# Router logits of an attention + MoE kernel: transposed x as the moving operand, the router matrix as the stationary one

### Which function is being tuned?

```python
x = layernorm(x + linear_attention(x, Wq, Wk, Wv) @ Wo.T)       # x: (8, 2048, 1024)
logits = einsum('bsh,eh->bse', x, Wg)                           # 8 experts
Sm = swapaxes(softmax(logits, axis=-1), 1, 2)
G, I = top_k(Sm, 512)                                           # each expert picks 512 tokens
ex = take_along_axis(x[:, None], I[..., None], axis=2)
h1 = gelu(einsum('bekh,ehf->bekf', ex, W1) + b1)
out = G[..., None] * (einsum('bekf,efh->bekh', h1, W2) + b2)
x = layernorm(x + zeros_like(x).at[b, I].add(out))
```

### What was edited?

The logits of a whole group are computed in `lgx(g)`: the 128x9 block of `wgc` is stationary and x moves through, 512 tokens at a time, into nine rows of the PSUM bank `b7`. The part from the attention (`gws`, `ndtf`) is added in the first `ymm` of the group, also over 512 columns. ScalarE copies the nine rows to SBUF (`lcp`), TensorE transposes them in four steps of 128 tokens (`lgtr`) to where the logits stood before, and VectorE copies four chunks' logits at once. The arithmetic type stays fp32.

```diff
@@ -161,6 +161,7 @@
         wqk = rsl(6, 0, 1024).rearrange("p (j m) -> p j m", j=8)
         wkv = rsl(6, 1024, 2048).rearrange("p (j m) -> p j m", j=8)
         wo_f = rsf(6, 1024, 1536).rearrange("p (j m) -> p j m", j=8)
+        lgt = ring[0:9, 6, 2048:3072].bitcast(F32)
         ndtf = ring[0:64, 6, 3072:4096].bitcast(F32)
         junk = ohb[:, 8:16, :].rearrange("p a b -> p (a b)")
         ktf = ohb[:, 0:8, :].rearrange("p a b -> p (a b)").bitcast(F32)
@@ -247,6 +248,9 @@
         s_gw = sem("s_gw")
         s_ge = sem("s_ge")
         s_y = sem("s_y")
+        s_lx = sem("s_lx")
+        s_lc = sem("s_lc")
+        s_lt = sem("s_lt")
         s_lg = sem("s_lg")
         s_sq = sem("s_sq")
         s_va = sem("s_va")
@@ -513,18 +517,28 @@
                 for j in range(8):
                     tensor.matmul(yt[:, 128 * j:128 * (j + 1)], xf[g][:, j, cs], IDF,
                                   is_transpose=True, start=(j % 4 == 0), stop=False)
-                if cc >= 1:
-                    tensor.wait_ge(s_lg, cc)
-                lo_ = 9 * c
-                for j in range(8):
-                    tensor.matmul(b7[:, lo_:lo_ + 9], xf[g][:, j, cs], wgc[:, j, :],
-                                  start=(j == 0), stop=False)
                 if c == 0:
                     tensor.wait_ge(s_nt, 2 * g + 2)
-                tensor.matmul(b7[:, lo_:lo_ + 9], ndtf[:, cs], gws[:], start=False, stop=True)
+                    tensor.matmul(b7[0:9, :], gws[:], ndtf, start=False, stop=True
+                                  ).then_inc(s_lx, 1)
                 tensor.matmul(yt[:, 0:512], ndtb[:, cs], wot[:, 0:512], start=False, stop=True)
                 tensor.matmul(yt[:, 512:1024], ndtb[:, cs], wot[:, 512:1024],
                               start=False, stop=True).then_inc(s_y, 1)
+
+            def lgx(g):
+                tensor.wait_ge(s_x[g], 16)
+                if g > 0:
+                    tensor.wait_ge(s_lg, g)
+                for j in range(8):
+                    tensor.matmul(b7[0:9, :], wgc[:, j, :], xf[g][:, j, :],
+                                  start=(j == 0), stop=False)
+
+            def lgtr(g):
+                tensor.wait_ge(s_lc, g + 1)
+                for c in range(4):
+                    mm = tensor.transpose(b7[:, 9 * c:9 * (c + 1)],
+                                          lgt[:, 128 * c:128 * (c + 1)], IDF[0:9, 0:9])
+                mm.then_inc(s_lt, 1)
 
             def pick(e):
                 tensor.wait_ge(s_oh, e + 1)
@@ -570,18 +584,23 @@
             mm.then_inc(s_gw, 1)
             proj(1)
             num(0)
+            lgx(0)
             trn(0)
             for g in range(1, NG):
                 ymm(g - 1, 0)
                 attn(g)
+                lgtr(g - 1)
                 ymm(g - 1, 1)
                 if g + 1 < NG:
                     proj(g + 1)
                 ymm(g - 1, 2)
                 num(g)
+                lgx(g)
                 ymm(g - 1, 3)
                 trn(g)
-            for c in range(4):
+            ymm(3, 0)
+            lgtr(3)
+            for c in range(1, 4):
                 ymm(3, c)
 
             for r in range(6):
@@ -772,12 +791,15 @@
                                      ALU.mult).then_inc(s_nd, 1)
 
             def nrm_a(cc):
-                vector.wait_ge(s_y, cc + 1)
-                lo_ = 9 * (cc % 4)
-                vector.tensor_copy(lgs[:, cc, :], b7[:, lo_:lo_ + 9]).then_inc(s_lg, 1)
-                vector.wait_ge(s_lg, cc + 1)
-                dv(vector.tensor_tensor(m2[:, cc:cc + 1], lgs[:, cc, 8:9], lgs[:, cc, 8:9],
-                                        ALU.mult))
+                if cc % 4 == 0:
+                    g = cc // 4
+                    vector.wait_ge(s_lt, g + 1)
+                    vector.tensor_copy(lgs[:, cc:cc + 4, :].rearrange("p c e -> p (c e)"),
+                                       b7[:, 0:36]).then_inc(s_lg, 1)
+                    vector.wait_ge(s_lg, g + 1)
+                    dv(vector.tensor_tensor(m2[:, cc:cc + 4].unsqueeze(2),
+                                            lgs[:, cc:cc + 4, 8:9], lgs[:, cc:cc + 4, 8:9],
+                                            ALU.mult))
                 vector.wait_ge(s_sq, cc + 1)
                 vector.scalar_tensor_tensor(var[:, cc:cc + 1], ssq[:, cc:cc + 1], 1.0 / D,
                                             m2[:, cc:cc + 1], ALU.mult,
@@ -1109,6 +1131,12 @@
                 scalar.activation(ndtf, b6b[0:64, 0:512], AF.Copy).then_inc(s_nt, 1)
                 scalar.activation(ndtb, b6b[0:64, 0:512], AF.Copy).then_inc(s_nt, 1)
 
+            def lcp(g):
+                scalar.wait_ge(s_lx, g + 1)
+                if g == 0:
+                    scalar.wait_ge(s_gw, 1)
+                scalar.activation(lgt, b7[0:9, :], AF.Copy).then_inc(s_lc, 1)
+
             def sqr(cc):
                 scalar.wait_ge(s_y, cc + 1)
                 scalar.activation(junk, yy[cc % 2][:], AF.Square,
@@ -1132,6 +1160,7 @@
             scalar.wait_ge(s_cf, 16)
             exps(1)
             ndt(0)
+            lcp(0)
             for g in range(1, NG):
                 sqr(4 * g - 4)
                 rsq(4 * g - 4)
@@ -1149,6 +1178,7 @@
                 rsq(4 * g - 1)
                 ndt(g)
                 smx(g - 1)
+                lcp(g)
             for c in range(4):
                 sqr(12 + c)
                 rsq(12 + c)
```

### What did one profiled run look like?

How to read it: one execution, slowest core, us unless ns; L and a number is a source line. 1 busy time by engine, 2 the same in 40 slices (tenths; PEclk the granted TensorE clock), 3 DMA queues, 4 the chain that set the end, 5 groups by cost and what they waited for, 6 DMA issues and landing times.

```text
span 1239.9 us, 14400 instructions; the slowest of 8 cores (1227.1 to 1239.9 us)
## 1 busy us (share of the span) xinstructions
PE 1044.3 (84%) x5250; PEld 528.2 (43%) x5250; DVE 281.5 (23%) x793; ACT 286.7 (23%) x447; POOL 247.2 (20%) x351
## 2 busy tenths in 40 slices
PE   3979903899999999999999999999999999970050
PEld 2768802344444444444444444444444444430020
DVE  2364362641200120011002001200110010045563
ACT  2232201330242034113402420341133024100001
POOL 1311121112151132113211411331132112100001
PEclk8675555999999999999999999999999999995575
DMA  9983279679999999999999999999999999825432
GB/s 274 188 197 127 108 136 180 108 135 163 171 156 181 172 160 163 188 165 162 185 172 171 165 181 170 172 162 180 172 170 163 182 170 164 177 84 178 136 119 102
DMA packets 55800, 201.86 MB, mean 163 GB/s; under 512 B 6564, under 2 KB 7076, under 8 KB 55220
## 3 DMA queue, kind: packets, MB, share of 16 engines
q0 software_dynamic: 44976, 162.16, 77.6%
q1 hardware_dynamic: 10756, 38.80, 9.0%
HBM read 298.05 MB, written 37.75 MB: 271 GB/s over the span
## 4 chain that ended last, share of the span: by engine, by line
PE 74%; DVE 10%; DMA 5%; issue 4%; another core or an unknown queue 3%; ACT 1%; DVEq 1%; POOL 0%; SPq 0%; ACTq 0%; POOLq 0%
PE yA L610 32%; PE yB L652 16%; PE yA L652 8%; PE b L652 8%; PE b L520 4%; DMA ring<-x1acc 2%; DVE cmp L988 1%; PE b L554 1%; DMA outsb<-x1acc,idx 1%; PE b L454 1%; DVE fst L1017 1%; PE yB L514 1%; DMA exg<-x1b,idx 1%; PE yA L514 1%
## 5 line engine op out<-in xcount | busy, mean ns | idle before, releaser
L610 PE MATMUL yA<-exg,ring 128*128 128x512 bf16 x2048 | 450.0, 380 | 1.2 <-DVE exg L970 1.1
L610 PEld LDWEIGHTS yA<-exg,ring 128*128 128x128 bf16 x2048 | 199.4, 98 | 240.6 <-issue 3.2
L652 PE MATMUL yB<-ring,h 128*128 128x512 bf16 x1024 | 233.6, 382 | 73.0 <-DVE outsb L1070 73.0
L1170 ACT ACTIVATE h<-yA,b1f 128x512 bf16<-128x512 f32 x256 | 175.9, 687 | 290.1 <-PE yA L610 289.9
L357 POOL DMA_DIRECT2D ring<-w x128 | 73.0, 570 | 637.9 <-PE yA L610 290.1
L652 PEld LDWEIGHTS yB<-ring,h 128*128 128x128 bf16 x1024 | 100.6, 98 | 195.9 <-issue 77.1
L652 PE MATMUL b<-ring,h 128*128 128x512 bf16 x512 | 115.7, 379 | 0.0
L652 PE MATMUL yA<-ring,h 128*128 128x512 bf16 x512 | 115.2, 379 | 0.0
L1070 DVE SCALAR_TENSOR_TENSOR outsb<-yB,G,gb 128x512 f32<-128x512 f32 x28 | 21.0, 751 | 395.3 <-PE yB L652 381.6
L1190 ACT ACTIVATE gb<-b2bc,G 128x512 f32<-128x512 f32 x56 | 38.7, 716 | 170.2 <-DVE outsb L1070 170.2
L652 PEld LDWEIGHTS b<-ring,h 128*128 128x128 bf16 x512 | 50.1, 98 | 60.4
(11 more groups left out here) (199 smaller groups left out, 614.1 us busy)
## 6 DMA issues: line engine op xcount, KB each, us to landing
ring<-w POOLq DMA_DIRECT2D x256, 512.0 KB, 26.1
x1acc<-ring SPq DMA_DIRECT2D x16, 512.0 KB, 2.9
ring<-x1acc SPq DMA_DIRECT2D x12, 512.0 KB, 5.7
out<-ring SPq DMA_DIRECT2D x12, 512.0 KB, 3.2
h<-x SPq DMA_DIRECT2D x2, 2048.0 KB, 15.0
x1b<-ring SPq DMA_DIRECT2D x16, 256.0 KB, 2.2
outsb<-x SPq DMA_DIRECT2D x1, 2048.0 KB, 25.7
exg<-x SPq DMA_DIRECT2D x1, 2048.0 KB, 31.5
```

Source lines behind the costliest of these rows:

```text
L610: mm = tensor.matmul(o, wt[:, k, 128 * (kk % 4):128 * (kk % 4 + 1)], exT[:, k, :], start=(k == 0), stop=(k == 7))
L652: mm_ = tensor.matmul(bank[s], h1[:, 512 * (8 * q + f) + 128 * s:512 * (8 * q + f) + 128 * (s + 1)], wt[:, f, :], start=(q == 0 and f == 0 ...
L1170: scalar.activation(h1[:, 512 * kk:512 * (kk + 1)], yA[:, 512 * (kk % 2):512 * (kk % 2) + 512], AF.Gelu_apprx_tanh, bias=b1f[:, kk, e:e + ...
```

### How fast was the old version?

| | before |
|---|---|
| time, median of 3 runs | 1247.56 us (1246.74 to 1250.59) |
| time of the profiled execution | 1241.66 us |
| its span, slowest core | 1239.9 us (cores 1227.1 to 1239.9) |
| TensorE busy | 1044.3 us (84%) |
| VectorE, ScalarE, GpSimd busy | 281.5, 286.7, 247.2 us |
| last router and output matmul of the first stage ends | about 156 us |
| first matmul of expert 0 | about 208 us |

### What did the forecast say?

TensorE at clock 0.50 was taken to set the first stage's pace: roughly 53 us removed, about 38 us added, 10 us gained elsewhere, 25 us resulting, about 12 us arriving. Predicted 1236 us, range 1224 to 1249 us.

### Faster or slower?

Faster: a run takes 1.2% less time than it did.

| | before | after |
|---|---|---|
| time, median of 4 runs | 1249.01 us (1246.74 to 1250.59) | 1234.53 us (1233.02 to 1234.72, and one of 1272.59) |
| ratio | 1 | 0.9881 (95% interval 0.9856 to 0.9907) |
| time of the profiled execution | 1241.66 us | 1233.02 us |
| span, mean of the eight cores | 1234.8 us | 1223.9 us |
| last output product of the first stage starts, mean of the eight cores | 153.4 us | 141.5 us |

The kernel became faster by 14.5 us by the medians and by 10.9 us by the spans of the two profiled executions. Executions in which the cores of a die showed a lower mean granted clock than the others and took longer are left out of every ratio here: one of after (1272.59 us), and further down two of the changed kernel and one of the kernel before, each without the router product.

A forecast was written before the change was run, and what follows sets the result against it.

The forecast's parts named there:

- the product and its attention part took 53 us: Sixteen first-stage chunks, router product 3.21 us and attention part 0.52 us each, put roughly 53 us on the path, removed by the change.
- the clock stays at 0.50 under the nine-column product: Router product with nine moving columns is mostly weight loading, so TensorE's clock stays at 0.50 under it.
- an fp32 matmul over 512 columns costs as much as four bf16 passes: New router block: four passes estimated per fp32 matmul, 1.75 us at clock 0.50, half at 1.00.
- the added work would be about 38 us: New router blocks, nine fp32 matmuls per group: 63 us at clock 0.50, 31 us at 1.00, about 38 us expected.
- the clock would stay up for the chunks behind, worth 10 us: Chunks behind each new block: the raised clock is kept up, gaining 10 us on transposes and output products.
- some 12 us of the saved work would not arrive: First stage: of 25 us saved, about 8 us go to chunk pacing and about 4 us to copying and transposing back.
- each chunk would be paced by squares, root and normalization: Chunks left with 1.4 to 2.8 us of TensorE work take some 3 us with handovers; costs about 8 us.
- Copying and transposing back: Returning the logits to their place in four groups was to take about 4 us.
- the gain would come mostly in the last two groups, and go through to the end: About 12 us, mostly from the last two groups, reaches the end because token choice and experts start that much earlier.
- The way to the other side: Clock stays 0.50 under the streamed product: 63 us replace 60 us, plus copies, about 1252 us; slower had chance 0.10.

### Why was the prediction right, and where a term of it was off?

The main cause: the router product costs TensorE less, because in the new form it runs at 2.4 GHz (granted clock 1.00) and in the old one mostly at 1.2 GHz (0.50). At the same clock the two forms cost about the same. Here is the old form at clock 1.00, in the kernel before (chain of waits, one chunk):

```profile
64.29 1.69 PE b L520 x16
```

Four such chunks would be 6.76 us a group; the streamed form takes 6.96 us. At clock 0.50 it is 12.8 us (4 x 3.21) against 13.9 us (in the last block about 4 of the 16 records took the first 3.5 us, 0.87 us each). So nothing was saved in cycles; the old product took 45.3 us of TensorE (12 chunks at 3.21 us, 4 at 1.69 us), the new one 29.6 us (three blocks at 6.96 us, the last 8.69 us). With the old form put into the new block and nothing else different but the attention part in nine columns and the way back of the logits, the clock fell from 1.00 to 0.50 within three of the four blocks although TensorE never paused, and was 0.50 throughout the last (13.80 of 13.80 us busy). That kernel took 1247.88 us where the kernel before took 1237.11 us on the same chip: slower, ratio 1.0085 (interval 1.006 to 1.011), while the changed kernel stands at 0.9881 (0.9856 to 0.9907). With the new form cut into 128 columns it was 0.9907 (0.9885 to 0.993), the same within the intervals. What the clock follows, in such a block, is which operand moves: under nine columns behind each load of a 128x128 block of x it fell, under x streaming past nine stationary columns it rose or stayed. Whether the short stream or the large load does it is open.

The Trainium skill, in "TensorE: Matmul & The Clock Gate", Part 1, says that the gate is set by how busy TensorE has been of late and that activity releases it. The trace agrees for the streamed block, which began at 0.51 and reached 1.00 under its own stream; for the nine-column block the measurement decides otherwise: busy 13.80 of 13.80 us by the trace, at 0.50.

Step by step:

- That the product and its attention part took 53 us held as time of TensorE: 45.3 us and 7.5 us (12 x 0.52 + 4 x 0.32) are 52.8 us. As time on the path it was too much: with the product alone taken out of the kernel before, that kernel became 26.5 us faster, for 45.3 us of TensorE.
- That the clock stays at 0.50 under the nine-column product held for 12 of 16 chunks; four ran at 1.00 in the kernel before, interleaved with other work. Under the same product in one block per group it did fall.
- That an fp32 matmul over 512 columns costs as much as four bf16 passes held: 6.96 / 8 = 0.87 us at clock 1.00, where a bf16 output product over 512 columns takes 0.22 us. The Trainium skill, in "FP8 and Floating Point Precision", TensorE Precision Notes, gives four passes for true fp32; the trace agrees in the price, 0.87 against 0.22 us.
- That the added work would be about 38 us was a little high: 29.6 us of stream and 4.8 us of attention part, 34.4 us. Three of the four blocks found the clock at 1.00 from the start.
- That the clock would stay up for the chunks behind, worth 10 us, was the step that was over-sized. Transposes and output products took 38.3 us of TensorE where they took 44.5 us: 6.2 us. The stream is the cause of about half of it: with the streamed product taken out of the changed kernel they took 41.3 us. In the last ten us of the stage, where TensorE waits between them, they run wholly at 0.50 again.
- That some 12 us of the saved work would not arrive was right in its sum, not in its parts. The work fell by 52.8 - 34.4 + 6.2 = 24.6 us in these prices, and 11.9 us were gained at the end of the stage; on the slowest cores TensorE waits 19.1 us in the stage where it waited 8.9 us.
  - Forecast were 8 us because each chunk would be paced by squares, root and normalization. The wait for normalized rows is 3.2 us in the last two groups, where there was none before; but 3.5 us of the same wait went away further ahead, and so did 2.9 us for the copy of a chunk's logits.
  - The wait for ScalarE's copies of the attention output rose from 0.3 to 6.1 us, which the forecast did not have. They stand behind the squares and the root of the chunk before, and the product that used to run meanwhile now runs earlier, in its block. Another 5.6 us, from nothing, are waited by the projection of the next group, for VectorE's running sum of the attention or, on most cores, for ScalarE's cast of x.
  - Copying and transposing back were forecast at 4 us. TensorE waits 4.2 us for the copy (4.0 us of it once, where the copy stands behind a softmax on ScalarE that waits for VectorE) and the transposes take 2.1 us.
  - With the product removed from both kernels the new arrangement still ended about 3 us earlier than the old one. So it is the product's place, and not the way back by itself, that keeps gain back. The old form of the product in the new block points the same way: there TensorE waits 13.9 us in the stage, 4.9 us more than before, and is busy 5.0 us more.
- That the gain would come mostly in the last two groups, and go through to the end, held: on the slowest cores 1.1 us up to the projection of group 3, 12.3 us from there to the last output product (the last ten of 16 chunks); by the mean of the cores 11.9 us at that product, 11.1 us at the first expert matmul and 10.9 us at the end.

The predicted 1236 us against 1234.53 us is closer than the terms were, and that is in part luck: 3.6 us too much for the new work and 3.8 us too much for the gain on other work cancel, and about the forecast time was lost, but in part to waits that the forecast did not name. The gain forecast was about 12 us, the measured one 14.5 us by the medians. The way to the other side, a clock that stays at 0.50 under the stream, did not come true.

### What carries over to other kernels?

When a matmul has one narrow side (here nine columns), let the wide operand move and the narrow one stand, even where the count of cycles says that it is even: here it was even in cycles, and the granted clock made the difference of 6.96 us to about 12 us a block. Look at the granted clock and the weight loads of the stretch beside the busy time: here TensorE was busy for all of a 13.80 us block, its weight loads too, and ran at half clock. And where a product is moved out of an interleaved place into a block, count what it covered there: here TensorE waited about 10 us more in the stage after the move.

### What was not expected?

- The granted clock fell from 1.00 to 0.50 some 3 us into a block in which TensorE was busy without a gap with fp32 matmuls of nine columns; the matmul records begun per us (two for each) went from 11 to 6.
- Cutting the streamed product into pieces of 128 columns, with four times the weight loads, cost 0.13 us a block (7.09 against 6.96 us).
